# A fused decoder layer: engine loops written out, self-attention staged another way across ScalarE, VectorE and TensorE

**Trace summary.** One profiled execution on the slowest core, in us unless ns is written; L12 is line 12 of the kernel. 1 busy time (PEld: TensorE's weight loads), 2 busy tenths in 40 slices (PEclk: granted clock), 3 DMA queues, 4 the chain that ended last, 5 costly groups with the idle time before them and its releaser, 6 DMA issues.

```text
span 1976.1 us, 58657 instructions
## 1 busy us (share of the span) xinstructions
PE 1783.3 (90%) x14762; PEld 1324.7 (67%) x14762; DVE 1757.4 (89%) x7783; ACT 1389.6 (70%) x4166; POOL 1244.9 (63%) x2011
## 2 busy tenths in 40 slices
PE   4888888689999999999999999999999999999962
PEld 3666666567777777777777777767777777777731
DVE  5999999825999999999999999999999999999997
ACT  3555555467788878787777777787777778788742
POOL 3111111135788777777777777777777777777763
PEclk8999999989999999999999999999999999999975
DMA  4111111100011000101001111011000101000000
GB/s 109 38 36 36 36 36 37 28 5 15 20 28 26 22 21 21 31 25 28 19 26 30 28 26 26 24 29 27 22 24 22 31 24 26 25 24 24 22 21 17
DMA packets 111868, 55.19 MB, mean 28 GB/s; under 512 B 72177, under 2 KB 103281, under 8 KB 111685
## 3 DMA queue, kind: packets, MB, share of 16 engines
q0 software_dynamic: 40960, 27.78, 5.7%
q1 hardware_dynamic: 70726, 25.73, 5.0%
HBM read 222.83 MB, written 4.19 MB: 115 GB/s over the span
## 4 chain that ended last, share of the span: by engine, by line
PE 49%; DVE 15%; issue 9%; ACT 5%; DVEq 1%; POOL 1%; DMA 0%; ACTq 0%; SPq 0%; POOLq 0%
PE bank L859 9%; PE bank L843 8%; PE bank L895 8%; PE bank L877 8%; PE bank L886 7%; PE bank L869 4%; DVE prod L1414 3%; DVE key_y L1323 2%; DVE best_y L1314 2%; ACT xprobs L1021 2%; DVE prod L1384 2%; PE bank L854 2%; PE bank L826 1%; PE bank L921 1%; DVE ntop L1204 1%
## 5 line engine op out<-in xcount | busy, mean ns | idle before, releaser
L1163 POOL DMA_INDIRECT rows<-in_table,index x512 | 532.4, 1040 | 169.8 <-issue 157.5
L1021 ACT ACTIVATE xprobs<-bank,ntop 128x128 f32<-128x128 f32 x1024 | 359.2, 364 | 36.2 <-DVE ntop L1204 36.1
L1150 POOL TENSOR_TENSOR xprobs<-xprobs,xinv 128x512 f32<-128x512 f32 x256 | 266.4, 1040 | 109.2 <-DVE xinv L1212 103.1
L843 PEld LDWEIGHTS bank<-kv_t,fold_a 128*128 128x128 f32 x2048 | 260.6, 193 | 78.5 <-issue 40.3
L895 PE MATMUL bank<-fold_g,ex_t 128*128 128x512 f32 x512 | 274.0, 617 | 42.8 <-DVE key_y L1323 29.7
L859 PE MATMUL bank<-kv_t,xq_t 128*128 128x128 f32 x2048 | 297.4, 288 | 0.0
L843 PE MATMUL bank<-kv_t,fold_a 128*128 128x128 f32 x2048 | 278.3, 279 | 2.0 <-ACT xq_t L1011 1.6
L859 PEld LDWEIGHTS bank<-kv_t,xq_t 128*128 128x128 f32 x2048 | 248.6, 191 | 30.8 <-issue 0.2
L877 PE MATMUL bank<-xprobs_t,kv 128*128 128x512 f32 x512 | 263.6, 597 | 0.0
L1403 DVE SCALAR_TENSOR_TENSOR bank<-rows,lin_g,bank 128x256 f32<-128x256 f32 x512 | 246.0, 480 | 0.5
L886 PE MATMUL bank<-fold_b,z_t 128*128 128x128 f32 x2048 | 239.2, 275 | 0.0
(11 more groups left out here) (165 smaller groups left out, 3762.9 us busy)
## 6 DMA issues: line engine op xcount, KB each, us to landing
x_t<-in_xT SPq DMA_DIRECT2D x128, 64.0 KB, 2.0
rows<-in_table,index POOLq DMA_INDIRECT x512
x_row<-in_x SPq DMA_DIRECT2D x64, 64.0 KB, 1.8
c_row<-in_ctx SPq DMA_DIRECT2D x128, 32.0 KB, 2.1
result<-result SPq DMA_DIRECT2D x64, 64.0 KB, 1.5
factors<-in_wq_t SPq DMA_DIRECT2D x1, 512.0 KB, 5.0
factors<-in_wk_t SPq DMA_DIRECT2D x1, 512.0 KB, 6.3
factors<-in_wv_t SPq DMA_DIRECT2D x1, 512.0 KB, 7.4
```

What stands on the lines that cost most here:

```text
L843: last = nc.tensor.matmul(q_ps[:, h * P:(h + 1) * P], fold_a[:, 4 * c + h, :], x_tokens, start=True, stop=True)
L1021: nc.scalar.activation(probs[u % 2][:, i, :], scores_ps[u % 2][:, i * P:(i + 1) * P], ACT.Exp, bias=ntop[u % 2][:, i:i + 1], accum_out=tot ...
L1150: nc.gpsimd.tensor_tensor(probs[u % 2][:, :, :], probs[u % 2][:, :, :], inv[u % 2][:, :].rearrange("p (i k) -> p i k", k=1).broadcast_to([ ...
L1163: nc.gpsimd.indirect_dma_start(out=rows[n.slot][:, h, :], out_offset=None, in_=table, in_offset=bass.IndirectOffsetOnAxis(ap=index[n.slot] ...
```

**Starting point.**

| what | value |
|---|---|
| median of 3 runs | 1980.14 us (1977.01 to 1980.85) |
| the profiled execution, its own time | 1977.86 us |
| its span | 1976.1 us |
| TensorE busy | 1783.3 us (90%) |
| VectorE busy | 1757.4 us (89%) |
| ScalarE busy | 1389.6 us (70%) |
| GpSimd busy | 1244.9 us (63%) |
| mean granted TensorE clock | 0.974 |

**Computes.**

```python
x = _layernorm(x + _L0_attn_ref(x, ...))          # causal self-attention, 16 heads of 8
x = _layernorm(x + _L0_xattn_ref(ctx, x, ...))    # cross-attention, 16 heads of 64
x = _layernorm(x + _L0_ffn_ref(x, ...))           # product keys, 8 gathered experts per token

def _L0_attn_ref(batch, W_qkv, ...):
    qkv = sn_dense(batch, W_qkv, u_qkv, sigma_qkv)
    q, k, v = jnp.split(qkv, 3, axis=-1)          # then split into 16 heads
    att = jnp.einsum('bhqd,bhkd->bhqk', q, k) * scale
    att = jnp.where(causal[None, None] == 0, big_neg, att)
    att = jax.nn.softmax(att, axis=-1)
    x = jnp.einsum('bhqk,bhkd->bhqd', att, v)
    return sn_dense(x.transpose(0, 2, 1, 3).reshape(b, n, d), W_proj, u_proj, sigma_proj)
```

**Change tried.** The functions that made the hardware loops are gone: every step of both stages is written out in the program, and the extra no-operations behind waits in loops (`wait_apart`) go with them. In self-attention the spread of the keys is four ScalarE copies with a scale by head in place of one VectorE multiplication; the normalisation is one ScalarE activation with scale and bias, for which GpSimd computes the bias in two more small operations. The projection writes to the unused half of a score bank, queries and keys have two tiles each and a load of their own a pair further ahead, and the order of work in each engine's step is another.

```diff
-    def __init__(self, base, off):
-        self.base, self.off = base, off
-        self.t = 2 * base + off
-        self.slot = off % 2
-        self.turn = base + off // 2
+    def __init__(self, t):
+        self.t, self.slot, self.turn = t, t % 2, t // 2
 
     def at(self, d):
-        return Pair(self.base, self.off + d)
+        return Pair(self.t + d)
 
     def real(self):
-        return not isinstance(self.t, int) or 0 <= self.t < PAIRS
+        return 0 <= self.t < PAIRS
 
 
 def wait(eng, sem, value):
 
-    if isinstance(value, int) and value <= 0:
-        return
-    eng.wait_ge(sem, value)
-
-
-def wait_apart(eng, sem, value):
-
-    if isinstance(value, int):
-        return wait(eng, sem, value)
-    eng.wait_ge(sem, value)
-    eng.nop(nofuse=True)
-
-
-def steps(eng, body, first, last, ahead, behind):
-
-
-
-
-    peeled = behind + 3
-    for s in range(first, peeled):
-        body(Pair(0, s))
-    turns = (PAIRS - ahead - peeled) // 2
-    with eng.Fori(0, turns) as i:
-        body(Pair(i, peeled))
-        body(Pair(i, peeled + 1))
-    for s in range(2 * turns + peeled, last + 1):
-        body(Pair(0, s))
+    if value > 0:
+        eng.wait_ge(sem, value)
+
+
+def steps(body):
+
+    for s in range(-EDGE, PAIRS + EDGE):
+        body(Pair(s))
...
+        xq_t = [sb(f"xqk_t{p}", [P, 2, SEQ]) for p in range(2)]
         x_row = [sb(f"x_row{p}", [P, DIM]) for p in range(2)]
-        q_t = sb("q_t", [P, 2 * SEQ])
-        k_blocks = sb("k_blocks", [P, 2, 4, SEQ])
+        q_t = [sb(f"q_t{p}", [P, 2 * SEQ]) for p in range(2)]
+        k_blocks = [sb(f"k_blocks{p}", [P, 2, 4, SEQ]) for p in range(2)]
...
-        projected_ps = bank[:, 7, 2 * P:2 * P + DIM]
-        LOOP = {"ahead": 2, "behind": 1}
...
+            def step(s):
+                n = s
+                if n.real():
+                    wait(sp, q_copied, n.t - 1)
+                    sp.dma_start(xq_t[n.slot][:, :, :],
+                                 xT[:, bass.ds(n.t * P, P)].rearrange("d (b s) -> d b s", b=2)
+                                 ).then_inc(qt_loaded[n.slot], 16)
+                n = s.at(-1)
                 if n.real():
                     wait(sp, v_spread, 2 * (n.t - 1))
                     for c in range(2):
                         sp.dma_start(x_t[n.slot][:, :, c, :],
                                      xT[:, bass.ds(n.t * P, P)].rearrange("d (b s) -> d b s", b=2)
                                      ).then_inc(t_loaded[n.slot], 16)
-                n = n.at(-1)
+                n = s.at(-4)
                 if n.real():
                     wait(sp, resid_done, n.t - 1)
                     sp.dma_start(x_row[n.slot][:, :], x[bass.ds(n.t * P, P), :]).then_inc(row_loaded[n.slot], 16)
-            steps(sp, step, 0, PAIRS + 1, **LOOP)
+            steps(step)
...
+            def scores(n, r):
+
+                if r.real():
+                    wait(pe, shifted, r.t + 3 if r.at(3).real() else PAIRS)
+                    pe.wait_ge(heads_scaled, r.t + 1)
+                    wait(pe, resid_done, r.t)
+                    nc.tensor.matmul(projected_ps, heads_out_t[:, :], w_self[:, 3 * DIM:4 * DIM],
+                                     start=True, stop=True).then_inc(projected, 1)
                 if not n.real():
                     return
                 pe.wait_ge(q_copied, n.t + 1)
-                pe.wait_ge(k_spread, n.t + 1)
+                pe.wait_ge(k_spread, 4 * (n.t + 1))
...
-            def project(n):
-                if not n.real():
-                    return
-                pe.wait_ge(heads_scaled, n.t + 1)
-                nc.tensor.matmul(projected_ps, heads_out_t[:, :], w_self[:, 3 * DIM:4 * DIM],
-                                 start=True, stop=True).then_inc(projected, 1)
-
             def qkv(n):
 
-                m = n.at(1)
+                m = n.at(2)
                 if not n.real() and not m.real():
                     return
-                wait(pe, q_copied, n.t + 1)
-                wait(pe, k_spread, n.t + 1)
+                wait(pe, q_copied, m.t if m.real() else PAIRS)
+                wait(pe, k_spread, 4 * (m.t if m.real() else PAIRS))
                 wait(pe, v_spread, 2 * n.t)
                 if m.real():
-                    pe.wait_ge(t_loaded[m.slot], 32 * (m.turn + 1))
+                    pe.wait_ge(qt_loaded[m.slot], 16 * (m.turn + 1))
                     for c in range(2):
                         last = nc.tensor.matmul(qkv_ps[:, c * P:(c + 1) * P], w_self[:, c * DIM:(c + 1) * DIM],
-                                                x_t[m.slot][:, :, 0, :], start=True, stop=True)
+                                                xq_t[m.slot][:, :, :], start=True, stop=True)
                 if n.real():
+                    pe.wait_ge(t_loaded[n.slot], 32 * (n.turn + 1))
                     for b in range(2):
                         last = nc.tensor.matmul(qkv_ps[:, (2 + b) * P:(3 + b) * P],
                                                 x_t[n.slot][:, b, :, :].rearrange("p c s -> p (c s)"),
@@ -453,7 +443,7 @@
                     return
                 pe.wait_ge(turned_copied, n.t + 1)
                 pe.wait_ge(v_spread, 2 * (n.t + 1))
-                wait(pe, resid_done, n.t)
+                wait(pe, heads_scaled, n.t)
...
-                scores(s.at(1))
-                turn(s)
-                project(s.at(-1))
-                qkv(s.at(1))
-                values(s)
-            steps(pe, step, -3, PAIRS + 3, **LOOP)
+                qkv(s.at(2))
+                values(s.at(1))
+                scores(s.at(3), s)
+                turn(s.at(2))
+            steps(step)
...
-                wait(act, scores_done, n.t)
-                nc.scalar.activation(q_t[:, :], qkv_ps[:, 0:P], ACT.Copy).then_inc(q_copied, 1)
+                wait(act, scores_done, n.t - 1)
+                nc.scalar.activation(q_t[n.slot][:, :], qkv_ps[:, 0:P], ACT.Copy).then_inc(q_copied, 1)
+
+            def spread(n):
+                if not n.real():
+                    return
+                act.wait_ge(qkv_done, n.t + 1)
+                wait(act, scores_done, n.t - 1)
+                for g in range(4):
+                    nc.scalar.activation(k_blocks[n.slot][:, :, g, :], qkv_ps[:, P:2 * P].rearrange("p (b k) -> p b k", b=2),
+                                         ACT.Copy, scale=head_of[:, g:g + 1]).then_inc(k_spread, 1)
+
+            def norm(n):
+                if not n.real():
+                    return
+                act.wait_ge(mean_shift_done, n.t + 1)
+                nc.scalar.activation(X[:, n.t, :], resid[:, :], ACT.Identity, bias=mean_shift[:, 0:1],
+                                     scale=rstd[:, 0:1]).then_inc(normed, 1)
 
             def v_copy(n):
                 if not n.real():
                     return
-                act.wait_ge(qkv_done, n.t + 2)
+                act.wait_ge(qkv_done, n.t + 3)
...
-                v_copy(s.at(1))
-                q_copy(s.at(2))
+                norm(s.at(-3))
+                v_copy(s)
+                turn_copy(s)
+                q_copy(s.at(3))
                 exps(s.at(1))
-                turn_copy(s.at(1))
-            steps(act, step, -3, PAIRS + 3, **LOOP)
+                spread(s.at(3))
+            steps(step)
...
+                nc.gpsimd.tensor_tensor(nmean[:, :], mv[:, 0:1], mones[:, 0:1], ALU.mult).then_inc(nmean_done, 1)
                 pool.wait_ge(eps_added, n.t + 1)
                 nc.gpsimd.tensor_tensor(rstd[:, :], var_eps[:, :], mhalf[:, 0:1], ALU.pow).then_inc(rstd_done, 1)
+                pool.wait_ge(nmean_done, n.t + 1)
+                pool.wait_ge(rstd_done, n.t + 1)
+                nc.gpsimd.tensor_tensor(mean_shift[:, :], nmean[:, :], rstd[:, :], ALU.mult).then_inc(mean_shift_done, 1)
 
             def step(s):
-                scale(s)
-            steps(pool, step, -3, PAIRS + 3, **LOOP)
+                scale(s.at(-2))
+            steps(step)
...
+                dve.wait_ge(scores_done, n.t + 4 if n.at(3).real() else PAIRS)
...
-            def spread(n):
-                if not n.real():
-                    return
-                dve.wait_ge(qkv_done, n.t + 1)
-                dve.wait_ge(q_copied, n.t + 1)
-                wait(dve, v_spread, 2 * n.t)
-                wait(dve, scores_done, n.t)
-                nc.vector.tensor_tensor(
-                    k_blocks[:, :, :, :],
-                    qkv_ps[:, P:2 * P].rearrange("p (b g k) -> p b g k", b=2, g=1).broadcast_to([P, 2, 4, SEQ]),
-                    head_of[:, :].rearrange("p (b g k) -> p b g k", b=1, k=1).broadcast_to([P, 2, 4, SEQ]),
-                    ALU.mult).then_inc(k_spread, 1)
-
             def aggregate(n):
                 if not n.real():
                     return
-                wait_apart(dve, stats_done, n.t + 1)
+                wait(dve, stats_done, n.t + 1)
+                wait(dve, mean_shift_done, n.t)
...
-            def norm(n):
```

(107 more changed lines are left out.)

**Forecast.** It took VectorE with its order of work to set self-attention's pace, and VectorE's pauses at loop turns to cost TensorE time in the second stage: 1980 - 30 - 26 = 1924 us, 8 times in 10 between 1892 and 1955 us.

**After the run.** Change in run time: -3.6%.

The changed kernel takes 1906.99 us (median of 4, 1905.58 to 1907.70), the kernel before, in the same series, 1978.58 us: a ratio of 0.9638, 95% interval 0.9621 to 0.9655, so 71.6 us less. The range of the prediction held it, though the gain is larger than the 56 us that were forecast.

What follows compares the result with a forecast made beforehand.

Steps and rivals of the forecast that it cites:

- The second stage gains because VectorE's pause at each turn ends: Second-stage loop: VectorE stands still 1.7 us at each of 21 turns; TensorE idles 3.2%, some 39 us.
- Without turns VectorE, 93% busy, becomes a close second limit, so I count two thirds: 26 us: Second stage: of TensorE's some 39 us idle in the loop, only 26 us are won, as VectorE nearly limits.
- 4.9 to 5.0 us a pair ... is 30 us: Self-attention: a pair falls from 5.43 us by 0.47 us, times 64, a gain of 30 us.
- VectorE with its order of work sets the pace: Self-attention: VectorE, 5.0 us busy a pair, limits; losing spread (0.69 us) and norm (0.34 us) leaves about 4.0 us.
- The chain through a single query tile and a single key tile: Self-attention: TensorE idles 0.94 us a pair before the first score matmul, behind VectorE's spread of the keys.
- The chain over scores, maximum, residual, scaling and shift: Self-attention: this chain back to the scores remains in the new order; a pair estimated at 4.9 to 5.0 us.
- the prediction kept it at 4.45: Self-attention: TensorE's busy time a pair stays at 4.45 us after the change.
- ScalarE takes over four copies and the norm and comes to 4.2 us a pair: Self-attention: ScalarE, 2.8 us busy a pair, takes four copies and a norm at 0.28 us each, reaching 4.2 us.
- The way to a slower end, ScalarE's added work stretching a pair to 5.7 us: Self-attention: spread and norm delay value and transposed copies, losing 17 us; slower end overall given 0.05.
- stalls like those of the turns: Slower case: straight-line code brings as many stalls as the turns did; with self-attention's 17 us loss, 1997 us.

**Why the prediction was right in its range, and what it got wrong.**

The main cause of the 71.6 us is the end of VectorE's loop in the second stage. With a hardware loop put back there on VectorE alone the changed kernel took 1945.15 us instead of 1906.99 us, so 38 us hang on it; with loops on the four other engines and none on VectorE it took 1907.67 us. Loops on all five engines of the second stage cost 41.2 us (1948.18 us). The rest is self-attention: some 8 us for its loops (the old kernel with all steps written out took 1931.04 us, 49.2 us less than the 1980.28 us of the kernel before in the same series, of which the second stage's loops are 41.2), and 24.0 us for the new order, buffers and placing. These pieces come from different series, between which the kernel before moved by up to 2.2 us, and are good to some 2 us. Of the 16 us by which the gain exceeded the forecast of 56 us, nearly all lie in the second stage.

**The second stage gains because VectorE's pause at each turn ends: right.** The prediction read the pause of 1.7 us at 21 turns, and TensorE's full busy share where steps were written out, and took both for the cost of the loop. In the kernel with a loop on VectorE alone the pause is there (34.7 us at 21 turns), and TensorE waits for VectorE 21 times each at two places, 28.7 us in sum. Without it TensorE is busy 500 of 500 us.

**"Without turns VectorE, 93% busy, becomes a close second limit, so I count two thirds: 26 us": this step failed.** The loops of the second stage were worth 41.2 us, a little more than the whole of TensorE's idle time in them, which the prediction had put at 39 us. VectorE did come to 97% busy (484 of 500 us), and it is no limit: with the pause gone TensorE has no wait for it from 700 to 1700 us. A share of 97% on the second engine took nothing from the first one's 100% here, where the waits between them are met by work done ahead. Most of the 16 us that TensorE lost in each 500 us were the pause passed on, 1.4 of 1.65 us a turn, and all of it came back.

**"4.9 to 5.0 us a pair ... is 30 us" for self-attention: the size was nearly right, the reason mostly not, so part of it is luck.** A pair takes 4.84 us, down from 5.41, and self-attention gained 32 us (1980.28 to 1948.18 us, with the second stage's loops put back). But the prediction reached this from VectorE's load: it said that "VectorE with its order of work sets the pace" and loses the spread and the norm, 1.03 us of work. With both put back on VectorE, in the new order, the kernel took 1912.70 us, only 5.7 us more, and a pair 4.92 us. With VectorE keeping all its work a pair is still 0.34 us shorter than the 5.26 us of the old order with its steps written out; whether relief alone would have helped in the old order no run shows. What the old order lost was time in which the two busiest engines had no input: VectorE stood 0.3 us a pair ahead of the spread until the queries were copied, and TensorE 0.7 us ahead of the scores until the keys were spread. The chain through a single query tile and a single key tile made these waits, and the prediction named it as the wait it saw but did not price it. The chain over scores, maximum, residual, scaling and shift, which the prediction expected to be left, is there after the change: VectorE has 0.56 us of idle time ahead of each row maximum, until the scores end.

```profile
149.69 0.69 PE L402 MATMUL bank<-k_blocks,q_t 32*64 32x256 f32 x16
...
150.49 1.23 DVE L567 TENSOR_REDUCE top<-bank 128x16 f32<-128x1024 f32 x1 [0.56 <-PE bank L402]
...
151.63 0.28 DVE L576 TENSOR_TENSOR resid<-x_row,bank 128x128 f32<-128x128 f32 x1
151.82 0.28 DVE L612 TENSOR_TENSOR heads_out_t<-bank,inv 128x128 f32<-128x128 f32 x1
...
152.03 1.22 DVE L583 TENSOR_TENSOR probs<-bank,top 128x1024 f32<-128x1024 f32 x1
...
153.12 0.62 PE L457 MATMUL bank<-probs_t,ones_blocks 128*32 128x128 f32 x16
...
153.67 0.49 PE L389 MATMUL bank<-w_self,heads_out_t 128*128 128x128 f32 x2
```

This is the timeline of the changed kernel (start, us, engine, what, idle before). Read it as a ring: scores end, maximum, residual, scaling, shift end at 153.25, and the projection, which now writes to a score bank, waits for the shift. TensorE starts it 0.4 us later and without idle time, as it has the sums (L457) to do until then. So the ring has some slack, and what fills the period is TensorE, busy 57.7 of 60 us, while VectorE is busy 50.5. That is 4.65 us a pair for TensorE, where the prediction kept it at 4.45: with the same matmuls, those of the projection are recorded with 326 ns in place of 275 and those of queries and keys with 293 in place of 275, and why is open. Whether the double tiles, the order or the projection's bank brings most of the 0.34 us was not tried apart.

**ScalarE takes over four copies and the norm and comes to 4.2 us a pair: right in sum.** Measured are 52.05 of 60 us, or 4.2 us in a period of 4.84. A single copy with a scale by head takes 362 ns, not 278, but the four overlap to 1.12 us a pair; the norm takes 505 ns. In the Trainium skill, ScalarE: Activation LUTs, section "What ACT_TABLE_LOAD costs", an activation with constant scale and bias is given as 186 ns plus 0.833 ns an element and each per-partition operand as 93 ns more, which makes estimates of 293, 386 and 479 ns for these three; the trace has 278, 362 and 505 ns, within 7% of them.

**The way to a slower end, ScalarE's added work stretching a pair to 5.7 us: it did not happen.** TensorE waited for ScalarE's value copy 5.9 us in 220 us of the changed kernel, 0.13 us a pair. Nor did straight-line code bring stalls like those of the turns: the 35.7 us of "issue" ahead of `gate_out`, the first instruction of VectorE's step, are gone, and 0.4 us of "issue" are left on VectorE from 700 to 1700 us.

**What to carry to other kernels.**

Find the first instruction of an engine's loop body and read the idle time ahead of it: if it says "issue", once a turn, it is what the loop costs that engine, and its worth is how much of it the busiest engine later waits out, not whose loop it is. Write out the loop of the engine that others wait for, even if it is not the busiest one. And before work is moved off an engine because its share is high, look at which wait opens the gap in each period: here second tiles and another order, together with another place for the projection, gave some three quarters of what was gained by restaging (18.3 of 24.0 us), and the moved work on top of them the rest.

**What the runs showed of the hardware that was not expected.**

A turn of VectorE's loop in the second stage costs 1.65 to 1.7 us of standing still, while TensorE's loop left no gap in its matmuls (499 of 500 us busy). The packets of the instruction queues in the whole execution, first of the changed kernel, then with the loop on VectorE alone:

```profile
q8 instruction: 123, 2.02, 0.4%
q14 instruction: 157, 1.29, 0.2%
```

```profile
q14 instruction: 224, 1.84, 0.3%
q8 instruction: 123, 2.02, 0.4%
```

The loop on VectorE raised them from 280 to 347, where loops on the other four engines and none on VectorE lowered them to 170. And in the kernel before, at each of the 25 pauses of VectorE over 1 us ahead of `gate_out`, a packet of queue 14 starts 1.9 to 2.1 us before that instruction, just as the pause begins, and two more start within 3.5 us after `gate_out` in all cases but one. This points to instructions that are fetched again at VectorE's turns; that the pause is the wait for them is not shown. The Trainium skill, Runtime: NRT & Kernel Launch, section "Instruction fetch mechanics", says that a taken branch to code outside the small window of instructions that is held makes the engine fetch it by DMA before it can go on. By that rule a long loop body pays at each turn; that fits the pause and the packets at the first instruction of VectorE's body, but no run here changed the length of a body, and TensorE's body of some 285 matmuls a turn left no gap, so it stays an explanation that was not tested. What the runs do show is that straight-line code was fed without a visible price: 280 packets of the instruction queues in place of 182 in the kernel before, and TensorE without a gap for 500 us.
